# Moving the second normalization and its transposes from the FFN stage into the output-projection stage

**Profiler page.** The page is one execution under the profiler, slowest core; times in us unless marked ns, Lnnn a source line. Parts: engine busy times, 40 slices in busy tenths (PEclk is TensorE's granted clock), DMA queues, the critical chain, the costliest instruction groups (busy, mean ns, idle before and its releaser), DMA issues.

```text
span 6970.9 us, 67557 instructions; the slowest of 8 cores (6904.3 to 6970.9 us)
## 1 busy us (share of the span) xinstructions
PE 4208.9 (60%) x23712; PEld 1906.4 (27%) x23712; DVE 1230.0 (18%) x2164; ACT 1664.1 (24%) x3289; POOL 209.6 (3%) x300
## 2 busy tenths in 40 slices
PE   3663765556666664956636646666666666567666
PEld 1231322222222231422213222222222222223222
DVE  1221312111212120100012213121212212101000
ACT  1332122222232321311113321323223232223111
POOL 0000000000000000000000000000000000000000
PEclk8776876666676776967767768666677776788777
DMA  4012156666661005321140012000000000164111
GB/s 87 31 37 18 43 117 140 134 137 132 139 134 36 18 13 154 139 103 61 61 98 31 31 22 47 17 20 17 25 16 22 20 17 22 27 172 156 64 61 63
DMA packets 290396, 467.00 MB, mean 67 GB/s; under 512 B 140321, under 2 KB 226593, under 8 KB 253217
## 3 DMA queue, kind: packets, MB, share of 16 engines
q0 software_dynamic: 88704, 199.77, 15.6%
q1 hardware_dynamic: 183458, 203.66, 9.4%
q10 hardware_dynamic: 17920, 59.26, 2.2%
HBM read 401.82 MB, written 100.66 MB: 72 GB/s over the span
## 4 chain that ended last, share of the span: by engine, by line
PE 55%; ACT 13%; DMA 11%; DVE 8%; issue 7%; another core or an unknown queue 3%; ACTq 1%; SPq 1%; DVEq 0%; POOL 0%; POOLq 0%
PE psA L903 6%; PE psA L635 6%; PE psA L377 6%; PE psA L1157 4%; PE psB L1157 4%; DMA stage_w_u<-wkvb 4%; PE psA L1029 3%; PE psB L1029 3%; PE psB L866 3%; ACT ptpool L883 3%; PE psB L871 3%; DMA r1f_u<-r_s 3%; PE psA L503 2%; PE psB L377 2%
## 5 line engine op out<-in xcount | busy, mean ns | idle before, releaser
L883 ACT ACTIVATE ptpool<-psB 128x512 bf16<-128x512 f32 (+3 forms) x1280 | 630.6, 531 | 747.9 <-PE psB L871 738.0
L866 PE MATMUL psB<-QnT_u,KnT_u 128*128 128x512 bf16 (+3 forms) x1280 | 510.1, 409 | 326.8 <-ACT ptpool L883 326.6
L903 PE MATMUL psA<-ptpool,Vh_u 128*128 128x512 bf16 (+3 forms) x1280 | 452.4, 401 | 282.4 <-DVE ptpool L890 224.1
L871 PE MATMUL psB<-QpeTa_u,kpeT_aug 66*128 66x512 bf16 (+3 forms) x1280 | 530.2, 414 | 97.3 <-DMA QpeTa_u<-sb_st 97.3
L635 PE MATMUL psA<-qa_nT,wqbnh_u 128*128 128x512 bf16 x1536 | 407.0, 433 | 188.5 <-DVE otst_u L962 150.3
L377 PE MATMUL psA<-wa_bf,ln1T_u 128*128 128x512 bf16 x1536 | 473.1, 422 | 60.3 <-DVE ln1T_u L350 47.7
L890 DVE TENSOR_TENSOR ptpool<-ptpool,maskT 128x128 bf16<-128x128 bf16 x512 | 115.5, 226 | 1738.8 <-ACT ptpool L883 1738.8
L1029 PE MATMUL psA<-wo_bf_u,OT_wo_u 128*128 128x512 bf16 x1024 | 227.0, 383 | 178.2 <-DMA wo_bf_u<-wo 178.2
L903 PEld LDWEIGHTS psA<-ptpool,Vh_u 128*128 128x128 bf16 x1280 | 130.8, 102 | 681.4 <-issue 663.8
L1109 ACT ACTIVATE ln2bf_u<-r1f_u,stat_ln 128x2048 bf16<-128x2048 f32 x32 | 67.0, 2092 | 927.0 <-DMA r1f_u<-r_s 927.0
L635 PEld LDWEIGHTS psA<-qa_nT,wqbnh_u 128*128 128x128 bf16 x1536 | 164.4, 109 | 443.0 <-issue 309.6
(11 more groups left out here) (152 smaller groups left out, 4631.2 us busy)
## 6 DMA issues: line engine op xcount, KB each, us to landing
acc_f<-fac POOLq DMA_DIRECT2D x128, 1024.0 KB, 8.4
xs_u<-x SPq DMA_DIRECT2D x32, 1024.0 KB, 4.9
xre_u<-x SPq DMA_DIRECT2D x32, 1024.0 KB, 5.3
r_s<-r1sb_u ACTq DMA_DIRECT2D x32, 1024.0 KB, 3.9
r1f_u<-r_s SPq DMA_DIRECT2D x32, 1024.0 KB, 6.7
out<-outsb_u SPq DMA_DIRECT2D x32, 1024.0 KB, 4.7
stage_w_u<-wqb SPq DMA_DIRECT2D x32, 768.0 KB, 5.1
stage_w_u<-wkvb SPq DMA_DIRECT2D x64, 256.0 KB, 3.2
```

What stands on the lines that cost most here:

```text
L866: E("tensor", lambda e, hb=hb, kt=kt, q0=q0, wd=wd, boff=boff: e.matmul(out=psB[:, boff:boff + wd], lhsT=KnT[hb][:, kt * 128:(kt + 1) * 12 ...
L871: E("tensor", lambda e, hb=hb, kt=kt, q0=q0, wd=wd, boff=boff: e.matmul(out=psB[:, boff:boff + wd], lhsT=kpeT_aug[:, kt * 128:(kt + 1) * 128],
L883: E("scalar", lambda e, q0=q0, wd=wd, boff=boff, pto=pto: e.activation(out=ptpool[:, pto + q0:pto + q0 + wd], in_=psB[:, boff:boff + wd], ...
L903: E("tensor", lambda e, hb=hb, kt=kt, q0=q0, wd=wd, pto=pto: e.matmul(out=psA[:, q0:q0 + wd], lhsT=Vh[hb][:, kt * 128:(kt + 1) * 128], rhs ...
```

**Starting point.**

| | before |
|---|---|
| time, median of 3 runs | 7035.57 us (6977.54 to 7119.42) |
| profiled execution | 6972.47 us, span of its slowest core 6970.9 us |
| spans of the 8 cores | 6904.3 to 6970.9 us |
| PE busy, share of the span | 4208.9 us, 60% |
| ACT busy | 1664.1 us, 24% |
| DVE busy | 1230.0 us, 18% |
| mean granted TensorE clock of this core | 0.731 |
| first output-projection stage (2724 to 2947 us) | PE busy 222.7 of 223 us, granted clock 0.99 |
| first FFN stage (2994 to 3549 us) | PE busy 337.7 of 555 us, granted clock 0.74 |

**Task.**

```python
x = x + attn(layernorm(x))            # attn ends in  out @ Wo ; this sum is called r1 in the kernel
mixed = einsum('btd,rde->bte', layernorm(x), factors)
mixed = mixed / sqrt(8) + bias
x = x + mixed
```

**Change tried.** ScalarE now normalizes a tile in the output-projection stage, right after its statistics, from r1 in SBUF. TensorE transposes it there into the PSUM half that the tile itself doesn't use, ScalarE copies the groups out, and a DMA stores the transposed tile (128 x 2048, bf16, 0.5 MB) in a new DRAM tensor. The projection matmuls of a tile also wait for the transposes of the tile before to be copied out. The FFN stage loads the transposed tile from DRAM; it still loads r1, now for the last addition alone.

```diff
@@ output-projection stage, per tile tt
             w0 = list(slot_marks[sl]) if tt < 2 else [(c_r1, r1_at[tt - 2])]
+            if tt >= 1:
+                w0.append((c_trF_ev, c_trF_ev.n))
...
             E("scalar", lambda e, tt=tt, bi=bi: e.dma_start(
                 out=r1_s[tt * 128:(tt + 1) * 128, :], in_=r1_sb[bi][:]),
               waits=[(c_ln2s, c_ln2s.n)], inc=c_r1w, inc_amt=16)
+            E("scalar", lambda e, tt=tt, bi=bi: e.activation(
+                out=ln2w[bi][:], in_=r1_sb[bi][:], func=AF.Identity,
+                bias=stat_ln2[:, 2 * tt:2 * tt + 1],
+                scale=stat_ln2[:, 2 * tt + 1:2 * tt + 2]),
+              waits=[(c_ln2s, c_ln2s.n)] + ([(c_trF, trFw_at[tt - 2])] if tt >= 2 else []),
+              inc=c_ln2)
+            tr_ps = psB if sl == "A" else psA
+            for g in range(4):
...
+                for j in range(4):
+                    blk = g * 4 + j
+                    E("tensor", lambda e, blk=blk, gs=gs, j=j, bi=bi, tr_ps=tr_ps: e.matmul(
+                        out=tr_ps[:, gs + j * 128:gs + (j + 1) * 128],
+                        lhsT=ln2w[bi][:, blk * 128:(blk + 1) * 128], rhs=ident[:],
+                        start=(j == 0), stop=(j == 3)),
+                      waits=(tw if j == 0 else []),
+                      inc=(c_trF if j == 3 else None))
...
+                E("scalar", lambda e, g=g, gs=gs, bi=bi, tr_ps=tr_ps: e.activation(
+                    out=ln2ts[bi][:, g * 512:(g + 1) * 512], in_=tr_ps[:, gs:gs + 512],
+                    func=AF.Copy),
+                  waits=evw, inc=c_trF_ev)
+            trFw_at[tt] = c_trF.n
+            E("scalar", lambda e, tt=tt, bi=bi: e.dma_start(
+                out=ln2t_s[tt], in_=ln2ts[bi][:]),
+              waits=[(c_trF_ev, c_trF_ev.n)], inc=c_l2w[bi], inc_amt=16)
@@ FFN stage, per tile tt (the normalization, the transposes and their copies are taken out)
+            E("sync", lambda e, tt=tt, bi=bi: e.dma_start(
+                out=ln2T[bi][:], in_=ln2t_s[tt]),
+              waits=[(c_l2w[bi], l2w_final[bi])] +
+                    ([(c_ffn, ffn_at[tt - 2])] if tt >= 2 else []),
+              inc=c_l2r[bi], inc_amt=16)
-            ffw = [(c_fld, fld_done), (c_trF_ev, trF_at[tt]), (c_bias, 2)]
+            ffw = [(c_fld, fld_done), (c_l2r[bi], c_l2r[bi].n), (c_bias, 2)]
...
-                  waits=[(c_ffn, ffn_marks[cci])] + (ov0 if cci == 0 else []),
+                  waits=[(c_ffn, ffn_marks[cci])] +
+                        ([r1r_mark] + ov0 if cci == 0 else []),
```

More of the change, by code:

```diff
@@ L112, in build_nc @@
     ot_s = nc.dram_tensor("ot_s", [NH, 128, S], BF16, kind="Internal")
+    ln2t_s = nc.dram_tensor("ln2t_s", [NT, 128, D], BF16, kind="Internal")
     ctx = ExitStack()
@@ L177, in build_nc @@
     c_mq = ch("mq"); c_mt = ch("mt"); c_mv = ch("mv"); c_sg = ch("sg")
+    c_l2w = [ch("l2w0"), ch("l2w1")]; c_l2r = [ch("l2r0"), ch("l2r1")]
     for fn in [
@@ L998, in _emit_seq @@
         r1_sb = [rsb(f"r1sb{i}", [128, D], F32) for i in range(2)]
+        ln2w = [rsb(f"ln2w{i}", [128, D], BF16) for i in range(2)]
+        ln2ts = [rsb(f"ln2ts{i}", [128, D], BF16) for i in range(2)]
         for hh in range(NH):
@@ L1013, in _emit_seq @@
         r1_at = {}
+        trFw_at = {}
+        l2w_at = {}
         for tt in range(NT):
@@ L1071, in _emit_seq @@
               waits=[(c_ln2s, c_ln2s.n)], inc=c_r1w, inc_amt=16)
-        slot_wo = {"A": [(c_r1, r1_at[14])], "B": [(c_r1, r1_at[15])]}
+            E("scalar", lambda e, tt=tt, bi=bi: e.activation(
[6 more added lines that the diff above has]
+            for g in range(4):
+                gs = 512 * (g % 2)
+                tw = [(c_ln2, c_ln2.n)]
+                if g < 2:
+                    if tt == 0:
+                        tw += slot_marks["B" if sl == "A" else "A"]
+                    else:
+                        tw.append((c_r1, r1_at[tt - 1]))
+                else:
+                    tw.append((c_trF_ev, c_trF_ev.n - 1))
+                for j in range(4):
[6 more added lines that the diff above has]
+                      inc=(c_trF if j == 3 else None))
+                evw = [(c_trF, c_trF.n)]
+                if g == 0 and tt >= 2:
+                    evw.append((c_l2w[bi], l2w_at[tt - 2]))
+                E("scalar", lambda e, g=g, gs=gs, bi=bi, tr_ps=tr_ps: e.activation(
[6 more added lines that the diff above has]
+              waits=[(c_trF_ev, c_trF_ev.n)], inc=c_l2w[bi], inc_amt=16)
+            l2w_at[tt] = c_l2w[bi].n
+        slot_wo = {"A": [(c_r1, r1_at[14]), (c_trF_ev, c_trF_ev.n)],
+                   "B": [(c_r1, r1_at[15]), (c_trF_ev, c_trF_ev.n)]}
         r1w_final = c_r1w.n
+        l2w_final = [c_l2w[0].n, c_l2w[1].n]
         close_right()
@@ L1078, in _emit_seq @@
         r1f = [rsb(f"r1f{i}", [128, D], F32) for i in range(3)]
-        ln2_bf = [rsb(f"ln2bf{i}", [128, D], BF16) for i in range(2)]
         ln2T = [rsb(f"ln2T{i}", [128, D], BF16) for i in range(2)]
@@ L1093, in _emit_seq @@
         outv_at = {}
-        trF_at = {}
-        trF_mm_at = {}
+        ffn_at = {}
         out_at = {}
@@ L1106, in _emit_seq @@
               waits=rw, inc=c_r1r[ri], inc_amt=16)
[L1107 to L1137, removed]
-            ffw = [(c_fld, fld_done), (c_trF_ev, trF_at[tt]), (c_bias, 2)]
+            r1r_mark = (c_r1r[ri], c_r1r[ri].n)
+            E("sync", lambda e, tt=tt, bi=bi: e.dma_start(
[4 more added lines that the diff above has]
+            ffw = [(c_fld, fld_done), (c_l2r[bi], c_l2r[bi].n), (c_bias, 2)]
             if tt >= 2:
@@ L1164, in _emit_seq @@
                         ffn_marks[cci] = c_ffn.n
+            ffn_at[tt] = c_ffn.n
             ov0 = [(c_out[bi], out_at[tt - 2])] if tt >= 2 else []
@@ L1183, in _emit_seq @@
                 (c_out[0], c_out[0].n), (c_out[1], c_out[1].n),
-                (c_ln2, c_ln2.n), (c_r1r[0], c_r1r[0].n), (c_r1r[1], c_r1r[1].n)]
+                (c_ln2, c_ln2.n), (c_r1r[0], c_r1r[0].n), (c_r1r[1], c_r1r[1].n),
+                (c_r1r[2], c_r1r[2].n), (c_l2r[0], c_l2r[0].n),
+                (c_l2r[1], c_l2r[1].n)]
         close_right()
```

**Effect.** The kernel now needs 5.9% more time.

| | before | after |
|---|---|---|
| time, median of 10 runs each | 7046.84 us (6959.14 to 7146.36) | 7414.19 us (7380.01 to 7493.42) |
| ratio to before, 95% interval | | 1.0586 [1.0531, 1.0641] |
| profiled execution, slowest core | 6970.9 us (core 5) | 7378.5 us (core 3) |
| PE busy | 4208.9 us, 60% | 4275.4 us, 58% |
| mean granted clock of that core | 0.731 | 0.726 |

The kernel became 5.9% slower. By the medians of all ten executions it is 367 us, or 5.2%: the ratio leaves out the slow executions, in which the cores of one die run at a lower granted clock, and the medians hold them. Outside the two stages little changed: the first projection stage starts at 2719.0 us (before 2724.3), and between the first FFN stage and the second projection stage lie 2638 us (before 2633).

What follows compares the result with a forecast made beforehand. The prediction took TensorE as full in the projection stage and a serial chain per tile as the FFN bound: plus 485 minus 117 is plus 368 us on 7035.6, about 7400, set at 7390 us, range 7290 to 7460.

Steps and rivals of the forecast that it cites:

- The wait that appears in the projection stage: Projection stage: TensorE stalls 14.6 us per tile, 8.7 from addition to store issue plus 5.9 for normalization and transposes.
- The slower restart: Projection stage: with such pauses, the 64 matmuls of a tile take 15.5 us instead of 14.0.
- The count: Projection stage: 16.1 us for 15 tiles of each of two sequences, last one overlapping the factor matrix load: plus 485 us.
- The FFN stage: FFN stage: 5.9 us per tile leave the chain, a load is added; net 3.9 us, 30 times: minus 117 us.
- The added load: FFN stage: a 0.5 MB load behind the 1 MB one on the same queue, estimated 2 us, upper bound 3.3 us.
- The load stays behind the output store: FFN stage, SyncE's order: the load stays behind the output store, so it is not prefetched.
- loads that run ahead of the stores: FFN stage, strongest way to end not slower: tiles fall from 34.5 to about 19 us, 465 us back, time near 7050.
- The sum: Whole kernel: plus 485 and minus 117 give plus 368 us on 7035.6, about 7400 us; set at 7390 us.

**Why the prediction was right, term by term.**

The forecast was 7390 us with a range of 7290 to 7460, slower by over 2% with a chance of 0.95; measured were 7414.19 us, 5.9% slower. The main cause of the loss: each tile's transposes stand in TensorE's program order between its own projection matmuls and the next tile's, and they wait for addition, statistics and normalization of that tile. TensorE, busy without a gap before, now pauses in every tile. With the transposes put one tile later, and all work and transfers kept, the projection stage went from about 478 us back to 268 us and the whole time to 7087.8 us, beside 7087.9 for the kernel before in the same comparison (ratio 0.999, interval 0.978 to 1.021).

- **The wait that appears in the projection stage, forecast at 14.6 us per tile.** Right: 14.87 us from the end of the matmuls to the next ones (3013.55 to 3028.42). The forecast took the time from the start of the addition to the end of the store's issue (8.7 us), which before ran hidden beside the matmuls, and added the 5.9 us that normalization and transposes took in the FFN stage. The hidden chain cost nothing before; its length became the price as soon as TensorE had to wait for it. The kernel before with only a wait for the statistics added, and no work, took 7348.3 us, and 24.6 us per projection tile instead of 13.8 on the two cores whose granted clock returned to 1.00 after each pause.
- **The slower restart, forecast at 1.5 us per tile.** Right in kind, a little small: a tile's matmuls took 15.85 us, while before the tiles followed each other every 13.81 us, so 2.04 us. The granted clock was 0.50 (1.2 GHz) in the first 4 us after the pause and 0.99 after that. The forecast had 15.5 us from a single FFN tile of the kernel before; the 16 tiles of that stage took 15.3 to 16.9 us, 15.9 on average. And its 14.0 us hold the end of the last matmul, which overlaps the next tile.
- **The count.** 15 tiles of each of two sequences, the last one hidden behind the load of the factor matrix. Right: 16.91 us times 15 is 254 us, and the stage grew by 256 us (222.6 to 478.5) in the first sequence. From the stage's last matmul to the first FFN matmul it is 51.4 us instead of 47.0 (over all cores and both sequences 46 to 52 against 42 to 47), so the last tile is hidden but for about 4 us. The forecast's own product, 16.1 us times 30, is 483 and not 485 us.
- **The FFN stage, forecast at minus 3.9 us per tile.** Right in sum: 538.2 to 477.3 us, 4.1 us for each of 15 tiles. The added load was set at 2 us and cost 1.24 in one tile of each trace: from the start of the addition to the landing of what the tile waits for it was 9.25 us before (3009.81 to 3019.06) and 10.49 after (3327.51 to 3338.00). The matmuls took back a little: 16.1 us on average over the stage's tiles against 15.9.
- **The load stays behind the output store.** Right, and this is where a much larger gain lay. With the two loads of the next tile issued ahead of the store, and nothing else changed, an FFN tile fell from 30.7 to 15.75 us where the granted clock was 0.99, and the FFN stage from 476 to about 252 us on the two cores that kept this clock in both sequences. The forecast named loads that run ahead of the stores as the way in which the time could end near 7050 us; it set the tile of that case at 19 us, and the run gave less, since the 8 bias matmuls (1.8 us instead of 3.6) and the 64 others (13.92 us) went at full clock as well. Nothing in the change's own order of issue brings it about.
- **The sum.** By stages of the two profiled cores: 256 us more in each projection stage, 61 and 57 us less in the FFN stages, 13 us more between them (103 against 90), 407 us in all, against 407.6 us between their spans and 367 us between the medians. The forecast's plus 368 us is therefore 40 us short of the traces: 27 in the projection stages (485 forecast, 512 measured), 13 between the stages, nothing in the FFN stages (117 both). That it equals the 367 us between the medians to 1 us is luck: the median of before lies 74 us above its profiled execution, that of after 34 us. Like for like, 5.9% of the 6970.9 us are 408 us. The two parts also add up when separated: with the new projection stage and the old FFN stage the kernel took 7563.6 us, a median of two runs, with stages of about 478 and 540 us.

Left open: whether the change in the better order is faster than the kernel before. By stages it is, by about 12 us per sequence (45 us lost, 61 gained, and about 4 more between the stages), but the interval of the whole time, 0.978 to 1.021, doesn't show it. Also open is what the loads issued ahead of the store are worth in whole time: the median of that run, 7129.2 us, holds cores at a lower granted clock, whose first FFN stages took 287 to 304 us instead of 252, and why the clock fell there no run shows.

**What to carry to other kernels.**

Work moved to the stage where its input is made ends up in a stage that may have no slack: look at which engine is full there, and read the length of the dependent chain (here addition, statistics, normalization), not only the moved work. If the moved instructions stand one tile later in the full engine's order, the chain stays hidden and a projection tile costs 3.0 us more instead of 16.9. And before moving work out of a serial stage, look at what starts its chain: in the kernel after, the loads that stand behind a store in SyncE's order cost the FFN stage 14.9 us per tile, more than three times what the move gained (4.1 us).

**What the runs showed of the hardware that was not expected.**

- The restart after a pause cost the same on average for two lengths of pause, but it came differently. With 8.7 us of idle time in every tile, 64 matmuls took 16.9, 16.05, 15.6, 15.4 and 15.3 us in turn, again and again (core 3 of that run), 15.85 on average; with 14.9 us in every tile (transposes included) the time settled at 15.85 us. Dense they take 13.98. So a single tile of such a stage can mislead by more than 1 us. The 2.8 us between the matmuls of two tiles in the kernel with the transposes one tile later, with the transposes in them, cost no clock: it stayed at 1.00, and the next 64 matmuls took 13.97 us.
- The transposes and their four copies took 2.8 us right behind dense matmuls (2881.01 to 2883.83), and 3.4 us behind the 11.5 us pause (3025.03 to 3028.42).
